# A GNN layer on one core: the remainder of the edges joins the last chunk, the flag is made early, six gather slots, and one more wait on GpSimd

**Profile.** How to read it: one execution, slowest core, us unless ns; L and a number is a source line. 1 busy time by engine, 2 the same in 40 slices (tenths; PEclk the granted TensorE clock), 3 DMA queues, 4 the chain that set the end, 5 groups by cost and what they waited for, 6 DMA issues and landing times.

```text
span 4067.4 us, 42721 instructions
## 1 busy us (share of the span) xinstructions
PE 1991.5 (49%) x10753; PEld 1828.6 (45%) x10753; DVE 2944.5 (72%) x4905; ACT 1235.3 (30%) x2243; POOL 3056.8 (75%) x3229
## 2 busy tenths in 40 slices
PE   2244455455544455544545444545544545544444
PEld 2244444454444445444445444445444445444443
DVE  2067777788777778776779777779777778777776
ACT  0123333233232333332333323233333223323322
POOL 7777777777777777777777777777777777777775
PEclk6566666666666667666656666667666666666666
DMA  7455555556555566555556555556555556655554
GB/s 229 138 167 170 168 170 170 166 181 177 171 171 168 170 174 184 171 166 168 171 172 186 171 172 167 169 170 188 171 169 170 170 167 183 180 168 168 168 169 117
DMA packets 379255, 696.37 MB, mean 171 GB/s; under 512 B 131281, under 2 KB 219767, under 8 KB 378751
## 3 DMA queue, kind: packets, MB, share of 16 engines
q0 software_dynamic: 152464, 413.48, 36.3%
q10 hardware_dynamic: 80765, 220.73, 16.6%
q1 hardware_dynamic: 145778, 59.40, 5.7%
HBM read 667.91 MB, written 31.81 MB: 172 GB/s over the span
## 4 chain that ended last, share of the span: by engine, by line
POOL 68%; issue 23%; DVE 6%; PE 1%; DMA 1%; POOLq 0%; DVEq 0%
POOL arena L541 64%; POOL held_x L531 3%; DVE scaled_x L736 1%; PE ps_sum L569 1%; DVE diff L713 1%; DVE ps_z L707 1%; DVE logit L721 1%; DMA arena<-table,src_at 1%; DVE hot_en L726 1%; DVE square L689 0%; POOLq L538 0%; DVE rstd L691 0%; DVE mix L770 0%; DVE y L772 0%; DVE own L747 0%
## 5 line engine op out<-in xcount | busy, mean ns | idle before, releaser
L541 POOL DMA_INDIRECT arena<-table,src_at x3083 | 2918.4, 947 | 939.9 <-issue 936.0
L569 PE MATMUL ps_sum<-scaled_x,hot_en 128*128 128x130 f32 x6446 | 1431.2, 408 | 1533.7 <-DVE scaled_x L736 1527.3
L569 PEld LDWEIGHTS ps_sum<-scaled_x,hot_en 128*128 128x128 f32 x6446 | 1332.3, 312 | 1605.2 <-issue 1604.3
L707 DVE TENSOR_TENSOR ps_z<-ps_z,arena 128x896 f32<-128x896 f32 x441 | 484.0, 1098 | 845.6 <-DMA arena<-table,src_at 817.6
L632 ACT ACTIVATE ps_log<-logit,b_col 128x7 f32<-128x7 f32 x461 | 124.4, 270 | 2643.4 <-DVE logit L721 2643.4
L721 DVE TENSOR_REDUCE logit<-diff 128x7 f32<-128x896 f32 x461 | 498.1, 1081 | 23.6
L713 DVE SCALAR_TENSOR_TENSOR diff<-ps_z,w_rows 128x896 f32<-128x896 f32 x461 | 502.7, 1090 | 15.8
L726 DVE TENSOR_TENSOR hot_en<-ps_win,rel 128x896 f32<-128x896 f32 x461 | 497.8, 1080 | 0.0
L625 ACT ACTIVATE hot_ne<-away,ones_col 126x896 bf16<-126x896 bf16 x461 | 479.8, 1041 | 43.6 <-ACT away L617 1.5
L736 DVE TENSOR_TENSOR scaled_x<-arena,ps_log 128x896 f32<-128x896 f32 x441 | 475.2, 1078 | 0.0
L617 ACT ACTIVATE away<-dst_rows,neg_ids 126x896 bf16<-126x896 int32 x461 | 473.9, 1028 | 2.6 <-issue 2.6
(11 more groups left out here) (82 smaller groups left out, 934.8 us busy)
## 6 DMA issues: line engine op xcount, KB each, us to landing
dst_rows<-in_dst ACTq DMA_DIRECT2D x460, 441.0 KB
arena<-table,src_at POOLq DMA_INDIRECT x3083
parts<-parts_of SPq DMA_DIRECT2D x461, 31.5 KB
parts_of<-stage SPq DMA_DIRECT2D x116, 96.0 KB, 1.9
winT<-in_x_cols SPq DMA_DIRECT2D x116, 64.0 KB
window<-in_x SPq DMA_DIRECT2D x116, 64.0 KB
out<-yout SPq DMA_DIRECT2D x116, 64.0 KB
arena<-in_x_turned ACTq DMA_DIRECT2D x25, 250.0 KB, 12.1
```

The source lines that it names most:

```text
L541: nc.gpsimd.indirect_dma_start(gath[:, slot_of(g) + t, :], None, table, ids)\
L569: last = nc.tensor.matmul(ps_sum[:, 0:SW], hot_en[:, b, t, :], scaled_x[:, b, t, :], start=(g == 0 and t == 0), stop=(stop and t == tiles_ ...
L707: v.tensor_tensor(ps_z[b][:, 0:n, :], ps_z[b][:, 0:n, :], u, ALU.subtract).then_inc(z_read, 1)
```

**Old kernel.**

| | before |
|---|---|
| median of 3 runs | 4070.85 us (4070.59 to 4071.34) |
| the profiled execution | 4069.24 us |
| its span | 4067.4 us |
| its mean granted TensorE clock | 0.641 |
| busy: GpSimd / VectorE / TensorE matmul / ScalarE | 75% / 72% / 49% / 30% |
| chain that ended last: GpSimd / issue / VectorE | 68% / 23% / 6% |

**Reference program.**

```python
def _L0_gnn_ref(x, src, dst, W1, b1, W2, b2, W4, b4):
    theta = x[dst] - x[src]
    w = jax.nn.sigmoid(jax.nn.relu(theta @ W1 + b1) @ W2 + b2)
    w_theta = w * theta
    agg = jax.ops.segment_sum(w_theta, dst, num_segments=n_nodes)
    indeg = jax.ops.segment_sum(jnp.ones((dst.shape[0], 1), x.dtype), dst, num_segments=n_nodes)
    return agg + indeg * (x @ W4 + b4)
x = _layernorm(x + _L0_gnn_ref(x, src, dst, ...), axis=-1)
```

**Patch.** Four things. The last full chunk takes the remainder as a fifth batch, so that there is one chunk less to finish, normalise and store. The flag is made in the prologue (a 1x1 matmul and two small VectorE operations ahead of batch 0) and no longer at the end. The ring has six slots and not five. And from the fourth batch of the ring on, GpSimd also waits until TensorE has done the own side of the batch three back in the ring's order (`z_ready`). The edits that take the chunk's extra column out of `base_i`, `base_f` and `step` are cut, but for one.

```diff
@@ -28,7 +29,7 @@
 SW = F + 2
 
 
-RB = 5
+RB = 6
 SLOTS = 4
 DR = 3
 
...
@@ -304,18 +305,21 @@
                 "g_same_ready", "g_to_ready", "g_sum_ready", "g_rows_ready", "g_xT_ready",
                 "g_xT_copied", "g_lin_ready", "g_y_ready", "g_chain", "gn_chain")]
 
-        last_chunk = z.chunks
+        last_chunk = z.chunks - 1
         all_batches = z.batches + 1
         first_tiles = RB * BT
 
         def chunk_of(g):
-            return g // NB
+            return min(g // NB, last_chunk)
+
+        def chunk_and_place(g):
+            return chunk_of(g), g - chunk_of(g) * NB
+
+        def end_of(c):
+            return all_batches if c == last_chunk else (c + 1) * NB
 
         def tiles_of(g):
             return z.tail_tiles if g == z.batches else BT
-
-        def edges_of(c):
-            return z.left if c == last_chunk else CHUNK
 
         held_chunk = {c: h for h, c in enumerate(z.held)}
         ringed = [g for g in range(all_batches) if chunk_of(g) not in held_chunk]
...
@@ -363,18 +367,17 @@
             link = Chain(dve, base_chain, 0)
             dve.wait_ge(first_in, 16)
             n, c = z.batches, z.chunks
-            v.tensor_scalar(base_i[:, 0:c], by_chunk(first_i, NB)[:, :, 0], z.last_base, None, ALU.min)
-            link(v.tensor_scalar(base_i[:, c:c + 1], first_i[:, n:n + 1], z.last_base, None, ALU.min))
+            link(v.tensor_scalar(base_i[:, :], by_chunk(first_i, NB)[:, :, 0], z.last_base, None, ALU.min))
             v.tensor_tensor(by_chunk(near_off, NB), by_chunk(first_i, NB), spread_over(base_i, c, NB), ALU.subtract)
-            link(v.tensor_tensor(near_off[:, n:n + 1], first_i[:, n:n + 1], base_i[:, c:c + 1], ALU.subtract))
+            link(v.tensor_tensor(near_off[:, n:n + 1], first_i[:, n:n + 1], base_i[:, c - 1:c], ALU.subtract))
             link(v.tensor_scalar(near_off[:, :], near_off[:, :], 0.0, float(P - NEAR), ALU.max, ALU.min))
             link(v.tensor_scalar(near_row[:, :], near_off[:, :], 3.0, None, ALU.mult))
             v.tensor_copy(base_f[:, :], base_i[:, :]).then_inc(base_ready, 1)
             dve.wait_ge(base_ready, 1)
             v.tensor_tensor(by_chunk(neg_ids, NB), by_chunk(near_off, NB), spread_over(base_f, c, NB), ALU.add)
-            link(v.tensor_tensor(neg_ids[:, n:n + 1], near_off[:, n:n + 1], base_f[:, c:c + 1], ALU.add))
+            link(v.tensor_tensor(neg_ids[:, n:n + 1], near_off[:, n:n + 1], base_f[:, c - 1:c], ALU.add))
             v.tensor_scalar(neg_ids[:, :], neg_ids[:, :], node_no[:, :], -1.0, ALU.add, ALU.mult).then_inc(base_ready, 1)
-            link(v.tensor_tensor(step[:, 1:c + 1], base_f[:, 0:c], base_f[:, 1:c + 1], ALU.subtract))
+            link(v.tensor_tensor(step[:, 1:c], base_f[:, 0:c - 1], base_f[:, 1:c], ALU.subtract))
 
         def place_rel(dve):
             v = nc.vector
...
@@ -469,7 +472,7 @@
                 .then_inc(parts_out[c % 2], 16)
             sp.wait_ge(parts_out[c % 2], 16 * (c // 2 + 1))
             sp.sem_inc(sp_gate, 1)
-            for g in range(c * NB, min(all_batches, (c + 1) * NB)):
+            for g in range(c * NB, end_of(c)):
                 load_parts(sp, g)
 
         def load_window(sp, c):
...
@@ -536,6 +539,9 @@
                 if n >= RB:
                     pool.wait_ge(scaled, ringed[n - RB] + 1)
                     pool.sem_inc(pool_gate, 1)
+                if n >= 3:
+                    pool.wait_ge(z_ready, ringed[n - 3] + 1)
+                    pool.sem_inc(pool_gate, 1)
                 for t in range(tiles_of(g)):
                     ids = bass.IndirectOffsetOnAxis(ap=src_at[:, g * BT + t:g * BT + t + 1], axis=0)
                     nc.gpsimd.indirect_dma_start(gath[:, slot_of(g) + t, :], None, table, ids)\
...
@@ -561,7 +567,7 @@
 
             def add_up(g):
                 b = g % 2
-                stop = g % NB == NB - 1 or g == z.batches
+                stop = g + 1 == end_of(chunk_of(g))
                 pe.wait_ge(hot_en_ready, g + 1)
                 pe.wait_ge(scaled, g + 1)
                 pe.wait_ge(wgt_col_ready, g + 1)
...
@@ -583,9 +589,10 @@
                 if k == z.groups // 2:
                     project_window(0)
             pe.wait_ge(turn_copied, z.groups)
+            check_tensor(pe)
             own_side(0)
             for g in range(all_batches):
-                c, j = divmod(g, NB)
+                c, j = chunk_and_place(g)
                 if g + 1 < all_batches:
                     own_side(g + 1)
                 if j == 0 and c < last_chunk:
...
@@ -738,7 +745,7 @@
                     .then_inc(scaled, 1)
 
             def take_sums(c):
-                dve.wait_ge(summed, min(all_batches, (c + 1) * NB))
+                dve.wait_ge(summed, end_of(c))
                 v.tensor_copy(sums[:, :], ps_sum[:, 0:SW]).then_inc(sums_out, 1)
 
             def take_window(c):
...
@@ -824,9 +831,10 @@
             take_window(0)
             take_high(0)
             low(0)
+            check_vector(dve)
 
             for g in range(all_batches):
-                c, j = divmod(g, NB)
+                c, j = chunk_and_place(g)
                 difference(g)
                 weigh(g)
                 if j == 0 and c:
...
@@ -846,8 +854,6 @@
                     normalise(c - 1)
                 if j == 3 and c + 2 <= last_chunk:
                     select_carry(c + 2)
-            finish_rows(last_chunk - 1)
-            normalise(last_chunk - 1)
             take_sums(last_chunk)
             finish_rows(last_chunk)
             normalise(last_chunk)
...
@@ -1075,7 +1081,6 @@
         def _(pe):
             pe.wait_ge(const_done, 1)
             windows_tensor(pe)
-            check_tensor(pe)
             unless_placed(pe, general_tensor)
 
         @block.scalar
```

More of the change, by code:

```diff
@@ L129, in build @@
         neg_ids = sb("neg_ids", [P, z.batches + 1])
-        base_i = sb("base_i", [P, z.chunks + 1], I32)
-        base_f = sb("base_f", [P, z.chunks + 1])
-        step = sb("step", [P, z.chunks + 1])
+        base_i = sb("base_i", [P, z.chunks], I32)
+        base_f = sb("base_f", [P, z.chunks])
+        step = sb("step", [P, z.chunks])
         extremes = sb("extremes", [P, 8])
@@ L384, in place_rel @@
             v.tensor_tensor(rel[:, lo:z.tiles], dst_at[:, lo:z.tiles],
-                            base_i[:, z.chunks:z.chunks + 1].to_broadcast([P, z.tiles - lo]), ALU.subtract)\
+                            base_i[:, last_chunk:z.chunks].to_broadcast([P, z.tiles - lo]), ALU.subtract)\
                 .then_inc(rel_ready, 1)
@@ L805, in judge @@
                     v.tensor_copy(extremes[0:n, 5:6], behind[0:n, full:z.tiles])
-                    v.tensor_reduce(extremes[:, 6:7], step[:, 1:z.chunks + 1], AX.X, ALU.max)
-                    link(v.tensor_reduce(extremes[:, 7:8], step[:, 1:z.chunks + 1], AX.X, ALU.min))
+                    v.tensor_reduce(extremes[:, 6:7], step[:, 1:z.chunks], AX.X, ALU.max)
+                    link(v.tensor_reduce(extremes[:, 7:8], step[:, 1:z.chunks], AX.X, ALU.min))
                 if piece == 3:
@@ L813, in judge @@
                     v.tensor_scalar(wrong[:, 10:11], base_f[:, 0:1], 0.0, None, ALU.not_equal)
-                    link(v.tensor_scalar(wrong[:, 11:12], base_f[:, z.chunks:z.chunks + 1], float(z.last_base), None,
+                    link(v.tensor_scalar(wrong[:, 11:12], base_f[:, last_chunk:z.chunks], float(z.last_base), None,
                                          ALU.not_equal))
@@ L1090, in _ @@
             windows_vector(dve)
-            check_vector(dve)
             unless_placed(dve, general_vector)
```

**After the run.** The kernel now needs 0.6% more time.

| | before | changed |
|---|---|---|
| median | 4071.0 us (4069.46 to 4071.54, 8 runs) | 4094.7 us (4091.51 to 4099.0, 8 runs) |
| ratio, 95% interval | | 1.006 (1.0049 to 1.0071) |
| the profiled execution, its span | 4069.24, 4067.4 us | 4092.0, 4090.2 us |

The account below looks back on a forecast made before the run. The prediction took GpSimd's 3083 gathers, one every 1.25 us, to bound the kernel. Its terms, 25 us of stops less 4.0 (sixth slot) and 4.4 (joined chunk), gave +16.6 us, or 4087 us, range 4074 to 4102.

Parts of the forecast that it names:

- The step that held: GpSimd's gathers around held chunks: batch 83 waits for batch 80's own side, one stop for each of five held chunks, 25 us.
- The term that was too small: GpSimd at batch 83: start at 876.85 against batch 80's own side ending at 881.81, 5.0 us lost, 25 us in all.
- The sixth slot, counted as 4.0 us back: GpSimd's ring: 13 semaphore waits, 4.0 us in all, are the most the sixth slot can give back.
- The joined chunk, counted as 4.4 us: Tail: one round of finishing and normalising goes; the two rounds before stood 4.46 us apart, so 4.4 us gained.
- The early flag, counted as nothing: Tail: the flag lies beside the last store, so making it early was counted as no gain.
- the forecast +16.6: Whole kernel: 25 us of stops less 4.0 for the slot and 4.4 for the joined chunk, slower, chance 0.80.

**Why the prediction was right on the direction and short on the size.**

It forecast 4087 us (4074 to 4102), slower, and 4094.7 us was measured.

**The main cause.** GpSimd bounds the kernel with 3083 gathers, one every 1.25 us. The rows of five chunks are gathered ahead (the "held" chunks), and GpSimd's ring skips their four batches each. While TensorE still works through those four, GpSimd gathers the three batches behind them; the new wait, on TensorE's own side (its one-hot product) of the batch three back in the ring's order, caps just that lead. GpSimd stood still five times, 6.4 to 7.1 us each, 32.8 us beyond its usual gaps, and nothing makes them up: the last gather started 31.4 us later. Without the wait the changed kernel took 4059.83 us, 10.0 us less than the kernel before; the wait alone, put into the kernel before, cost 35.5 us, with five stops in its trace that sum to 35.2 us. With the wait four back, and just as many waits less one, the kernel took 4060.74 us. With the wait kept three back but taken out at the five gathers where GpSimd had stood, the stop moved on to the next batch, 5.2 us each, and the kernel took 4087.57 us.

**The step that held.** The prediction named the batch at the first held chunk (83, waiting for the own side of batch 80), one stop for each held chunk, and that behind the stop the next own sides come in time. In the changed kernel's trace there are just five such gaps, each at the first gather of the fourth batch behind a held chunk.

**The term that was too small: 5.0 us for each stop, where 6.6 was measured.** The prediction took the gather at 849.26 for the last of batch 75, since its rows were used from 852.16 on, and so had batch 83 start at 876.85. Counted from the first gather, the last of batch 75 is the ring's gather number 532 (76 batches of 7), and the start of batch 83 is number 554, since 79 batches of 7 lie before it. In the trace of the kernel before:

```profile
848.02 0.94 POOL L541 DMA_INDIRECT arena<-table,src_at  x1 [0.30 <-issue]
...
875.61 0.94 POOL L541 DMA_INDIRECT arena<-table,src_at  x1 [0.30 <-issue]
```

That is one gather, 1.24 us, earlier, and five times that is 6.2 of the 7.8 us missed. The rest, 0.3 us for each stop, is what two things leave that were not counted. At the first stop the gather starts 0.79 us behind the end of the own side, not with it; and in the changed kernel the own side ended 5.64 us behind the time at which batch 83 would have started (875.87), not 6.20 us as in the trace before. The last gather of batch 75 started at 848.02 and its rows were used 4.1 us later; the last gather of the last full batch, at the kernel's end, started at 4037.43 and its rows were used at 4040.30, 2.9 us later. The trace's row of such a gather ends after 0.95 us, well before its data are there. The Trainium skill says so too (Perfetto Trace Analysis, section "DMA Instruction — SWDGE (GPSIMD)"): the reported end is that of making the descriptors, not of the movement. This trace agrees: 848.02 + 0.95 is 3.2 us before the rows were used.

**The sixth slot, counted as 4.0 us back.** As read it was wrong: the 13 waits for a slot in the kernel before are 0.30 us each, the gap that stands before every gather, and the one real stop of that execution, 0.7 us, isn't among them. Yet without the new wait five slots took 4062.83 us and six 4059.83 (the kernel before took 4069.8 us beside each), with 3.9 us of stops in the trace of five and none in that of six; the intervals of the two overlap. The size came near by luck, and by another sum.

**The joined chunk, counted as 4.4 us.** From the last gather to the last normalised rows the kernel before took 17.8 us and the changed one 13.0: 4.8 us. Another 1.7 us was gone behind it with the flag still made at the end, which the prediction hadn't. No run gave back the extra chunk alone: by subtraction, the 10.0 us that the change gains without its wait, less the flag's 1.8 and the sixth slot's 3.0, leave 5.2 us for it.

**The early flag, counted as nothing.** The flag says whether the general path has to run, and every engine reads it at the end. The making of it doesn't lie beside the last store at no cost: before, the flag was written behind the last rows, and SyncE stood 4.8 us at the program's end for TensorE, which reads it and branches; in the changed kernel it stood 0.2 us. Without the new wait, the flag put back at the end brought SyncE's wait to 3.1 us and the kernel to 4061.63 us against 4059.83 us, about 1.8 us more. The step that failed is that the tail was only followed to the last VectorE instruction, and not to the end of the span.

Together: the stops cost 7.8 us more than forecast, the slots gave 3.3 us less (0.7 for 4.0, where the one real stop of the kernel before is put down to them), an earlier first gather and the gathers' own lengths gave 0.7 us, and the tail gave 4.2 us more. That is 6.2 us, from the forecast +16.6 to the +22.8 us between the spans; the medians lie 23.7 us apart.

**What to carry to other kernels.**

A wait that is long past in the steady state can still bind where the order of the work skips something: count, at each such place, how many batches the bounding engine is ahead (in instructions from the first one, not from when data were used), and compare that with the distance of the wait. Idle time put down to a semaphore is only a stop if it is longer than the gap that the instruction always has; and a tail is followed to the end of the span, flags and end-of-program waits too.

**What the runs showed of the hardware that was not expected.**

- Acting on one flag at the program's end took far longer than writing it: 0.3 us on VectorE to write (4059.27 to 4059.58), and from there to the end of the span 7.8 us, of which SyncE waited 4.8 us for TensorE. Whether the read or the branch takes the time isn't shown. With the flag made early 4.8 us still lie between the last rows and the end, so making it early gave back only about 1.8 us.
- The length of a gather isn't quite fixed. In the profiled execution with the wait four back, with no stop at all, its mean was 949 ns in place of 947, 5.8 us more over 3083 gathers, and the last gather started at 4046.9 us in place of 4040.1 without the wait; that execution took 4066.59 us where the median is 4060.74. The profiled execution with the flag back at the end had the same 949 ns, with 4069.70 us where the median is 4061.63. Two nanoseconds a gather are most of what the tail gained (8.6 us).
- 437 more waits with an increment each on GpSimd's queue between the gathers cost nothing that shows: no gap beyond the 0.30 us, and 0.9 us between the medians.
